# Two-layer graph network: the second edge stage gathers rows of x1 and normalises them itself, with no pass over all nodes between the edge stages

### What is the reference?

```
h  = relu(layernorm(x))                       # per row: (x - mean) / sqrt(var + 1e-5)
x1 = x + attention_messages(h[src], h[dst])   # summed into rows src
h  = relu(layernorm(x1))
agg = segment_sum(h[src] @ weight[edge_type_8], dst)
out = x1 + relu(agg + h @ self_loop_weight + bias)
```

### Which lines change?

The second node pass and the tensor h2 go. `hg` holds four sets (SETS = 4, the same number of tiles as before, since the first edge stage needs them), and the second edge stage gathers rows of x1 four batches ahead. Each gathered batch is normalised in place, two batches ahead of its products: DVE takes the moments of its four tiles (`row_moments`), ACT takes the square root of variance plus epsilon (`row_deviation`), DVE takes the reciprocal and the bias (`row_affine`), and ACT applies scale, bias and ReLU to the four tiles (`row_normalise`). PE's `rel_turn` waits for that instead of the gather. The loops of the stage are written out for four batches instead of two. In the last pass SP issues the first eight loads of x1 as soon as the first edge stage has landed, ahead of its wait for `added2`.

```diff
+SETS = 4
-    h2 = nc.dram_tensor("h2", (ROWS, D), F32, kind="Internal").ap()
...
@block.sync
-            sp.wait_ge(added, 16 * J * NB)
-            for n in range(8):
-                second_body(n, n)
...
+            sp.wait_ge(added, 16 * J * NB)
+            for n in range(8):
+                sp.dma_start(n_x[n], node_rows(x1, n)).then_inc(third.loaded[n], 16)
             sp.wait_ge(added2, 16 * J * NB)
             for n in range(8):
                 last_body(n, n)
@block.gpsimd
-            node_scales(second)
...
-                    hg[:, J * u + j, :], None, h2,
+                    hg[:, J * q + j, :], None, x1,
...
+            def body2(b, q):
+                u = q % 2
+                if exists(b + SETS):
+                    gather2_may_start(b + SETS)
+                    gather2(b + SETS, q, 0)
+                    gather2(b + SETS, q, 1)
                 pool.wait_ge(sum2, b + 1)
                 pool.wait_ge(sidx2, b + 1)
                 scatter2(b, u, 0)
                 scatter2(b, u, 1)
+                if exists(b + SETS):
+                    gather2(b + SETS, q, 2)
+                    gather2(b + SETS, q, 3)
                 scatter2(b, u, 2)
                 scatter2(b, u, 3)
...
-            for u in range(4):
-                pool.wait_ge(second.h_out[u], 16 * (NN // 4))
-            for b in range(3):
+            pool.wait_ge(added, 16 * J * NB)
+            for b in range(SETS):
@block.vector
-            node_pass(second)
...
+            def row_moments(b, q, v):
+                arrived, biased = counts(dve, b * 16 + 64 - 16 * q, b - 1)
...
+                dve.wait_ge(gathered2[q], arrived)
+                if is_past(b, 2):
+                    dve.wait_ge(row_bias, biased)
+                for j in range(J):
+                    nc.vector.bn_stats(stats[:, J * v + j, :], hg[:, J * q + j, :]).then_inc(row_stats, 1)
...
+                dve.wait_ge(row_stats, here)
+                for j in range(J):
+                    nc.vector.bn_aggr(mv[:, J * v + j, :], stats[:, J * v + j, :]).then_inc(row_mv, 1)
+
+            def row_affine(b, v):
+                dve.wait_ge(row_dev, b + 1)
...
+                nc.vector.reciprocal(rstd[:, part], deviation[:, part]).then_inc(row_scale, 1)
+                dve.wait_ge(row_scale, b + 1)
+                nc.vector.scalar_tensor_tensor(nbias[:, part], mv[:, part, 0], -1.0, rstd[:, part],
+                                               ALU.mult, ALU.mult).then_inc(row_bias, 1)
...
+            def rel_body(b, q):
...
                     rel_mask(b, u, 0)
                 if exists(b - 1):
                     rel_add_up(b - 1, 1 - u, 3)
+                if exists(b + 2):
+                    row_moments(b + 2, (q + 2) % SETS, u)
                 if exists(b + 1):
                     rel_stage(b + 1, 1 - u)
                 if exists(b):
                     rel_add_up(b, u, 0)
                     rel_mask(b, u, 2)
+                if exists(b + SETS):
+                    gather2_rows(b + SETS, q)
                 if exists(b):
                     rel_add_up(b, u, 1)
                     rel_scatter_rows(b, u)
+                if exists(b + 2):
+                    row_affine(b + 2, u)
+                if exists(b):
                     rel_add_up(b, u, 2)
                 if exists(b + 1):
                     rel_repeats(b + 1, 1 - u)
...
+            row_moments(0, 0, 0)
+            row_moments(1, 1, 1)
+            row_affine(0, 0)
+            row_affine(1, 1)
@block.scalar
-            node_pass(second)
+            def row_deviation(b, v):
+                act.wait_ge(row_mv, J * (b + 1))
+                part = slice(J * v, J * (v + 1))
+                nc.scalar.activation(deviation[:, part], mv[:, part, 1], ACT.Sqrt, bias=eps_col[:]
+                                     ).then_inc(row_dev, 1)
+
+            def row_normalise(b, q, v):
+                act.wait_ge(row_bias, b + 1)
+                for j in range(J):
+                    last = nc.scalar.activation(hg[:, J * q + j, :], hg[:, J * q + j, :], ACT.Relu,
+                                                scale=rstd[:, J * v + j:J * v + j + 1],
+                                                bias=nbias[:, J * v + j:J * v + j + 1])
+                last.then_inc(rows_normal, 1)
...
+            def rel_body(b, q):
...
-                    for j in range(3):
-                        rel_mask(b, u, j)
+                    rel_mask(b, u, 0)
+                    rel_mask(b, u, 1)
+                if exists(b + 2):
+                    row_deviation(b + 2, u)
+                if exists(b):
+                    rel_mask(b, u, 2)
                 if exists(b + 1):
                     rel_turned(b + 1, 1 - u)
                 if exists(b - 1):
                     rel_sums(b - 1, 1 - u)
                 if exists(b):
                     rel_mask(b, u, 3)
+                if exists(b + 2):
+                    row_normalise(b + 2, (q + 2) % SETS, u)
@block.tensor
-                pe.wait_ge(gathered2[u], 16 * J * (b // 2 + 1) if isinstance(b, int) else b * 32 + 64 - 32 * u)
+                pe.wait_ge(rows_normal, b + 1)
```

More of the change, by code:

```diff
@@ L267, in build @@
         x1_out = [sem(f"x1_out{u}") for u in range(8)]
-        second = NodeSems("second")
         g2idx = sem("g2idx")
-        gathered2 = [sem(f"gathered2_{u}") for u in range(2)]
+        gathered2 = [sem(f"gathered2_{u}") for u in range(SETS)]
+        row_stats = sem("row_stats")
+        row_mv = sem("row_mv")
+        row_dev = sem("row_dev")
+        row_scale = sem("row_scale")
+        row_bias = sem("row_bias")
+        rows_normal = sem("rows_normal")
         edge2 = sem("edge2")
@@ L412, in _ @@
                 move_messages(b)
-            def second_body(n, u):
-                h_u = (u + 3) % 4
-                free, normal = counts(sp, NT * (n - 7), NT * (n - 4))
-                if exists(n, NN):
-                    if is_past(n, 8):
-                        sp.wait_ge(second.h, free)
-                    sp.dma_start(n_x[u], node_rows(x1, n)).then_inc(second.loaded[u], 16)
-                if exists(n - 5, NN):
-                    sp.wait_ge(second.h, normal)
-                    sp.dma_start(node_rows(h2, n - 5), n_h[h_u]).then_inc(second.h_out[h_u], 16)
-            sp.wait_ge(added, 16 * J * NB)
-            for n in range(8):
-                second_body(n, n)
-            with sp.Fori(8, NN - 7, 8) as n:
-                for u in range(8):
-                    second_body(n + u, u)
-            for n in range(NN, NN + 5):
-                second_body(n, n % 8)
             def last_store(n, u):
@@ L448, in last_body @@
                 free, stored, ready = counts(sp, n - 7, (n - 3) * 4 - 4 * s, n - 4)
-                if exists(n, NN):
-                    if is_past(n, 8):
-                        sp.wait_ge(out_ready, free)
+                if is_past(n, 8) and exists(n, NN):
+                    sp.wait_ge(out_ready, free)
                     sp.dma_start(n_x[u], node_rows(x1, n)).then_inc(third.loaded[u], 16)
@@ L617, in _ @@
             pool.wait_ge(sums_set, 16 * (NB + 1))
-            for u in range(4):
-                pool.wait_ge(second.h_out[u], 16 * (NN // 4))
-            for b in range(3):
-                gather2_may_start(b, b % 2)
+            pool.wait_ge(added, 16 * J * NB)
+            for b in range(SETS):
+                gather2_may_start(b)
                 for j in range(J):
-                    gather2(b, b % 2, j)
-            with pool.Fori(0, NB - 5, 2) as b:
-                for u in range(2):
-                    body2(b + u, u)
-            for b in range(NB - 4, NB):
-                body2(b, b % 2)
+                    gather2(b, b % SETS, j)
+            for b in range(SETS):
+                body2(b, b)
+            with pool.Fori(SETS, NB - 9, SETS) as b:
+                for q in range(SETS):
+                    body2(b + q, q)
+            for b in range(NB - 6, NB):
+                body2(b, b % SETS)
             node_scales(third)
@@ L1215, in rel_body @@
                     rel_mask(b, u, 3)
-            rel_turned(0, 0)
-            for u in range(2):
-                rel_body(u, u)
-            with act.Fori(2, NB - 3, 2) as b:
-                for u in range(2):
-                    rel_body(b + u, u)
-            for b in range(NB - 2, NB + 1):
-                rel_body(b, b % 2)
+                if exists(b + 2):
+                    row_normalise(b + 2, (q + 2) % SETS, u)
+            row_deviation(0, 0)
+            row_deviation(1, 1)
+            row_normalise(0, 0, 0)
+            row_normalise(1, 1, 1)
+            rel_turned(0, 0)
+            for b in range(SETS):
+                rel_body(b, b)
+            with act.Fori(SETS, NB - 9, SETS) as b:
+                for q in range(SETS):
+                    rel_body(b + q, q)
+            for b in range(NB - 6, NB + 1):
+                rel_body(b, b % SETS)
             def last_body(n, u):
```

(16 more changed lines are left out.)

77 lines of the change are left out of this document (40 added, 37 removed).

### Where does the old version spend its time?

How to read it: one execution, slowest core, us unless ns; L and a number is a source line. 1 busy time by engine, 2 the same in 40 slices (tenths; PEclk the granted TensorE clock), 3 DMA queues, 4 the chain that set the end, 5 groups by cost and what they waited for, 6 DMA issues and landing times.

```text
span 3854.0 us, 114356 instructions
## 1 busy us (share of the span) xinstructions
PE 2830.3 (73%) x41360; PEld 2027.8 (53%) x41360; DVE 2768.0 (72%) x6872; ACT 2670.1 (69%) x6035; POOL 2720.1 (71%) x2142
## 2 busy tenths in 40 slices
PE   0058888889898888888886028778777888776576
PEld 0047777777777777777775014334343434343565
DVE  6656666667666666666673877777777777776798
ACT  6857777777777777777774976666666666665676
POOL 3447777777777777777774548888888888887332
PEclk9999999999999999999997559999999999998888
DMA  9924444344444444444443963333333333332787
GB/s 349 415 93 85 85 80 85 80 87 84 84 86 85 86 83 83 87 82 81 85 87 56 323 222 40 40 41 41 41 41 41 41 41 41 41 41 34 251 288 262
DMA packets 395873, 413.78 MB, mean 107 GB/s; under 512 B 66026, under 2 KB 319743, under 8 KB 395828
## 3 DMA queue, kind: packets, MB, share of 16 engines
q0 software_dynamic: 150528, 128.58, 22.9%
q1 hardware_dynamic: 242026, 282.65, 21.8%
q10 hardware_dynamic: 3274, 2.02, 0.2%
HBM read 181.75 MB, written 179.85 MB: 94 GB/s over the span
## 4 chain that ended last, share of the span: by engine, by line
issue 37%; POOL 29%; DMA 11%; DVE 9%; PE 7%; ACT 5%; SPq 1%; POOLq 1%; ACTq 1%; DVEq 0%
POOL hg L513 11%; POOL agg L598 8%; POOL x L536 6%; POOL hg L581 3%; DMA hg<-h,g_idx 2%; DVE stats L665 2%; DMA agg<-summed_b,s_idx_b 2%; PE psum L1284 2%; DMA a_blk<-in_x 1%; DMA agg<-summed,s_idx 1%; ACT vT L1058 1%; DMA k_blk<-x 1%; ACT a_turned L1058 1%; ACT own_sc L1058 1%; DMA a_blk<-x 1%
## 5 line engine op out<-in xcount | busy, mean ns | idle before, releaser
L513 POOL DMA_INDIRECT hg<-h,g_idx x784 | 787.5, 1004 | 255.6 <-issue 247.2
L491 POOL TENSOR_TENSOR rstd<-var_e,minus_half 128x7 f32<-128x7 f32 x168 | 248.7, 1480 | 378.3 <-DVE var_e L672 288.9
L1450 PE MATMUL psum<-w_rel,hTs 128*128 128x512 f32 x784 | 407.6, 645 | 106.4 <-DVE own_sc L960 97.6
L581 POOL DMA_INDIRECT hg<-h,g_idx x392 | 391.3, 998 | 131.0 <-issue 124.9
L1124 ACT COPY k_blk<-psum 32x1024 f32<-32x1024 f32 x392 | 393.2, 1003 | 85.6 <-PE psum L1284 72.1
L799 DVE TENSOR_TENSOR q_tok<-psum,bq_cols 128x512 f32<-128x512 f32 x196 | 126.3, 686 | 432.5 <-PE psum L1284 432.4
L1450 PE MATMUL psum<-w_rel,hTd 128*128 128x512 f32 x784 | 382.9, 611 | 67.6 <-DVE own_sc L960 55.7
L1111 ACT COPY a_blk<-a_turned 32x1024 f32<-32x1024 f32 x392 | 409.1, 1044 | 9.4
L536 POOL DMA_INDIRECT x<-summed,s_idx x196 | 335.9, 1714 | 103.3 <-issue 66.8
L536 POOL DMA_INDIRECT x<-summed_b,s_idx_b x196 | 320.1, 1633 | 97.8 <-issue 72.6
L598 POOL DMA_INDIRECT agg<-summed,s_idx x196 | 313.6, 1600 | 73.1 <-issue 56.7
(11 more groups left out here) (200 smaller groups left out, 7800.8 us busy)
## 6 DMA issues: line engine op xcount, KB each, us to landing
m_dense<-m_strip SPq DMA_DIRECT2D x1568, 32.0 KB
agg<-b_self SPq DMA_DIRECT2D x98, 256.0 KB
k_blk<-x SPq DMA_DIRECT2D x56, 448.0 KB, 4.6
a_blk<-x SPq DMA_DIRECT2D x56, 448.0 KB, 4.8
hg<-h,g_idx POOLq DMA_INDIRECT x1176, 2.6
k_blk<-in_x SPq DMA_DIRECT2D x28, 448.0 KB, 8.1
x<-k_blk SPq DMA_DIRECT2D x28, 448.0 KB, 8.4
h<-own_sc SPq DMA_DIRECT2D x28, 448.0 KB, 4.4
```

Of the source, the lines that this page charges most:

```text
L491: nc.gpsimd.tensor_tensor(rstd[:, part], var_e[:, part], minus_half[:, part], ALU.pow).then_inc(s.rstd, 1)
L513: nc.gpsimd.indirect_dma_start(hg[:, 2 * J * u + s, :], None, h1, bass.IndirectOffsetOnAxis(ap=g_idx[:, 2 * J * u + s:2 * J * u + s + 1], ...
L581: nc.gpsimd.indirect_dma_start(hg[:, J * u + j, :], None, h2, bass.IndirectOffsetOnAxis(ap=g_idx[:, J * u + j:J * u + j + 1], axis=0)).the ...
L1450: last = nc.tensor.matmul(y[:, 512 * a:512 * (a + 1)], r_T[u][:, P * j:P * (j + 1)], w_rel[:, 4 * a:4 * (a + 1), :].rearrange("p r o -> p ...
```

### What were the times without the change?

| what | value |
|---|---|
| time, median of 3 runs | 3854.02 us (3842.34 to 3854.03) |
| the profiled execution's own time | 3855.79 us |
| its span, first to last instruction | 3854.0 us |
| mean granted TensorE clock | 0.937 |
| busy shares: PE, DVE, ACT, POOL | 73%, 72%, 69%, 71% |

### Did it help?

The kernel now needs 4.0% less time.

The changed kernel takes 3700.27 us (median of 4 runs, 3687.14 to 3703.62), the kernel before 3854.03 us beside it: a ratio of 0.9595, 95% interval 0.9559 to 0.9632. The forecast was 3708 us, with a range of 3688 to 3755. The profiled execution took 3703.62 us over a span of 3701.7 us, 152.3 us less than the span before, where the prediction's sum has 145.5 us less.

A forecast was written before the change was run, and what follows sets the result against it. POOL was taken to bound the second edge stage, 12.8 us per batch, with the second node pass holding everything for 162.0 us. Terms -148.9 + 5 + 6.6 - 1.1 - 7.1 = -145.5 us gave 3708 us, range 3688 to 3755.

The forecast's parts named there:

- The pass: Between last scatter into x1 and first gather: the second node pass's 162.0 us go, POOL restarting about 0.9 us after the landing.
- The start: Start of second edge stage: first product after 19.1 us, first scatter 21.5 + 2.5 later, giving back 13 of 162 us.
- The new chain: Second edge stage, fourth gather to next batch's first scatter: 7.55 of 7.69 us, 0.05 us lost per batch, +5 us.
- the 12.95: Sign in the second edge stage: POOL takes 12.8 to 12.95 us per batch if the forecast is right.
- Rival (a): Steady batches: the new chain binds, 0.2 to 0.55 us per batch, 3723 to 3757 us, centre 3738; chance 0.26.
- DVE slows POOL: Steady batches: 1.6 us more DVE work slows POOL in proportion, 0.07 us per batch, +6.6 us.
- rival (c): Steady batches: DVE shuts POOL out for all the added 1.6 us, +157 instead of +6.6, 3858 us; chance 0.03.
- Table loads: ACT's square root in the second edge stage: one table load more, at the stage's start, two in all.
- rival (b): ACT in the second edge stage: two table reloads per batch, 2 x 1.28 us, 3941 us; chance 0.05.
- Last pass: After the last scatter: early x1 loads and moments let POOL's first power start at 3566.9 instead of 3574.00, -7.1 us.
- The sum: Whole kernel: -148.9 + 5 + 6.6 - 1.1 - 7.1 = -145.5 us, giving 3708 us; forecast's chance 0.66.
- contention: Steady batches: the +6.6 us for POOL's instructions slowed by DVE's added work, 0 if it is not DVE's doing.

The follow-up runs named there:

- late loads: The changed kernel with the first eight loads of x1 for the last pass back behind the wait for `added2`; 3707.82 us, ratio 0.9614.
- moments later: The changed kernel with DVE's moments just ahead of the scatters' row numbers and ACT's square root behind the sums' copy; 3710.74 us, ratio 0.9617.
- control: The changed kernel run once more without any edit; 3706.75 us, ratio 0.9605.
- longer chain: The changed kernel with one more unused 512-column copy on ACT between square root and third mask of each batch; 3704.70 us, ratio 0.9596.
- everything together: The changed kernel with moments and square root later, the multiply's triangle in PSUM, and batch 0 finished before batch 1 is begun; 3695.15 us, ratio 0.9573.

### Why the prediction came out as it did

**The pass.** Right, and by its reason: 161.3 us against 161.1. POOL stood for 2.47 us between its last scatter and the first gather. The sign named for it, a gather within 2 us of the scatter, left out the scatter's own landing; SP's first load, which waits for the same landing, starts at 2122.58, and the gather follows it by 0.8 us, where 0.9 had been put in.

**The start.** The step was over-sized: 8.1 us given back instead of 12.3. Up to the first product 18.9 us were measured where 19.1 were worked out. The eight loads of x1 delayed the gathers by the 2 us allowed: the eighth starts at 2132.22, and DVE begins on its rows at 2136.88, 4.66 us later, where it is 2.60 us with the late loads. Wrong was the rest: from first product to first scatter it took 20.1 us, not 24. The 2.5 us added for the steps of batches 2 and 3 are not there. PE's first twelve matmuls took less as well, in its timeline:

```profile
2142.23 6.93 PE L1493 MATMUL psum<-w_rel,hTs 128*128 128x512 f32 x12 [0.89 <-ACT hTs L1217]
```

That is 6.93 us, where the twelve before took 8.49. These 1.6 us account for the whole difference of 1.4 to the 21.5 us before, so the added steps cost next to nothing here; that they lie beside PE's products is an inference, and no run took them out.

**The new chain.** This is the step that failed in its form. The prediction took one chain, equal in all 98 batches, with 0.14 us to spare and 0.05 us lost in each: 5 us. In three batches of four there are about 0.4 us to spare, because ACT's instructions overlap by 0.10 to 0.22 us each, 0.44 us in all, where 0.07 us of gap had been put in. Its timeline in the ordinary batch shown above:

```profile
2754.07 0.30 ACT L1202 ACTIVATE deviation<-mv,eps_col 128x4 f32<-128x4 f32 x1 [3.71 <-DVE mv L896]
2754.27 1.24 ACT L1234 ACTIVATE q_tok<-psum,ex 128x128 f32<-128x128 f32 x4
2755.29 0.65 ACT L1217 COPY hTs<-psum 128x512 f32<-128x512 f32 x1
2755.82 0.60 ACT L1223 COPY summed<-psum 128x512 f32<-128x512 f32 x1
```

In the fourth the sums come late by PE, which the prediction did not have in the chain at all: it held that PE's turn no longer waits for the gather, and that DVE's mask behind the new wait was covered by DVE's own 2.6 us. There, DVE's branch of 0.66 us and PE at its lower level come together, and POOL waits 13.6 us in all. In each of these batches ACT's copy starts 0.11 us behind PE's last sum, so it waits for PE and not for the moments. The moments' wait for the gather has its part in that DVE, and with it PE's third product, runs 0.8 us later against POOL than with the moments later. A batch of POOL's takes 13.00 us in the mean, over the 12.95 that was to show the forecast right. Keeping PE at work, or moving the moments behind the sums, takes most of the waits away; the branch by itself costs POOL nothing, as the batches at full speed show. Rival (a), the chain that binds with 0.2 to 0.55 us per batch, did not come true: the waits are 0.14 us per batch in the mean, below its lower end, fall on one batch of four, and come by PE and not by the mechanism it names.

**DVE slows POOL.** The 6.6 us in proportion to DVE's work were the wrong form. From first scatter to last gather POOL was busy 972.6 us with 747 instructions; the 981.3 us before, less one batch's eight (10.4 us), are 970.9, so 1.7 us were lost. DVE's busy time in 256 us grew by 25.7 us, in instructions with one SBUF tile as input, but for the bias (`row_affine`), 128x4 in 0.2 us. What slows POOL is the multiply of two SBUF tiles, and only where it is already running as a scatter starts. That accounts for the 1.7 us as well: eight scatters that start inside the multiply take over 1.7 us, together 2.2 us beyond 1.58, and before the change two did, with 0.5 us. So the added work cost POOL nothing by itself that these profiles show. The Trainium skill (SBUF — State Buffer, section "Who interferes with whom") says that a DVE instruction with at most one SBUF input, outside the two-port modes, does not contend with GpSimd, that one with two contends with a GpSimd instruction that reads SBUF, and that the order of issue decides who blocks. The traces agree on the first two: nothing lost to the added work, scatters of up to 2.10 us that start inside the multiply, none over 1.65 with one operand in PSUM. On the third they agree in half: a scatter that starts inside the multiply is held up, but a multiply that starts inside a running scatter takes 0.68 us as always, 82 times in the changed kernel. The prediction had held this rule against the whole added work, which for the most part has one input; rival (c) fell with that.

**Table loads.** Right: one load more, 1283 ns, at the start, and rival (b) with its hundreds of loads is false. The Trainium skill (ScalarE: Activation LUTs, section "Table sets: the hidden batching unit") had it that way, and the trace agrees: 2 loads in the whole span, for 98 Sqrt and thousands of copies and ReLUs.

**Last pass.** Right in mechanism: the first power stands behind the last scatter. The term of 7.1 was slightly small: 8.0 us against before over the mean of eight profiles, 9.0 by the late loads. The profile's 14.8 is more than these, and the control's 7.8 shows that the rest does not repeat.

**The sum.** The misses offset each other: start -4.2, chain +8.6, contention -4.9, last pass -0.9 by the mean and -7.7 in the profile, beside +1.7 from a first edge stage that ended later. That the total came within 6.8 us of the sum owes as much to this luck as to the terms.

### What carries over to other kernels?

When a pass between two stages is folded into the second, its time goes (161.3 us here), and the price is paid at the start of the stage (8.1) and in the chains that the moved work joins (13.6); put the moved work on each engine behind the instructions that the next release hangs on, and look again what it then runs beside. A chain that is worked out for one batch should be worked out for the batch behind a loop's branch as well, with what the engines in it do to PE's clock while they make it wait. Before DVE work is moved beside indirect DMAs, look which of it reads two SBUF tiles, and which instruction of POOL will start while it runs.

### What did the hardware show that was not expected?

PE's clock fell to half between one product and the next: after 3.35 us of waiting the granted clock was 0.50 for 6 us, and a product of 1.98 us took 3.78 us. After 2.67 us it was unchanged in the batch above, yet after 2.00 us a product took 3.52 us with the longer chain, and with everything together two products took 1.98 us after waits of 3.16 and 3.40 us, so these rows give no length of wait at which it falls.

An accumulating scatter on POOL that starts 0.12 us after a DVE multiply of two SBUF tiles took 2.01 us instead of 1.58. It is held up by about what is left of the multiply, less some 0.1 us; where it starts at most 0.02 us behind the multiply (four of the 12 cases in the changed kernel) it took 1.58 us at most, and with one operand of the multiply in PSUM it was never held up. A gather is held up too: the one that starts inside this multiply as the stage begins took 1.54 us with the moments later, with 0.65 us of the multiply left, instead of 1.02.
